# Seventeen of the 39 expert slots placed between the last pair's attention steps, and the projections split into a query step and a key step

## The edit

The 17 slots whose tiles are sure to be full when six pairs have been routed (2 x 1,536 rows in 8 experts) become early slots. The last iterations, from SA of the last pair (number 7) on, are written out as one list, `FINAL`, in which the steps of the early slots (`MOE`) stand between the attention and routing steps; other PSUM banks are used there for CA of pair 7 (`last_home`). The slot table is computed in two parts: 13 operations for the early slots after six pairs, four that keep what was used, and 14 for the other 22 slots after the last pair. Every projection is split into `project` (query side) and `project_keys`, and every `spread_terms` into a query part and `spread_keys`; for CA of pair 7 the key steps stand among the steps of pair 6. The first layer's weights move into the space of SA's `km`, the second layer's into that of SA's `qm`, each by one DMA. The early warm-up of Gelu is gone. Slot steps keep their work per slot.

```diff
+def full_tiles_at_least(tokens):
+    return -(-(TOPK * tokens - EXPERTS * (P - 1)) // P)
...
+    KNOWN = PAIRS - 2
+    EARLY = full_tiles_at_least(KNOWN * 2 * P)
+    LATE = SLOTS - EARLY
...
-        w1 = SA.pt_all[:, :].rearrange("p (e f) -> p e f", e=EXPERTS)
-        w2 = CA.pt_all[:, :].rearrange("p (e c d) -> p e c d", e=EXPERTS, c=FC)
+        w1 = SA.over_km[:, 0:EXPERTS * F].rearrange("p (e f) -> p e f", e=EXPERTS)
+        w2 = SA.over_qm[:, :].rearrange("p (e c d) -> p e c d", e=EXPERTS, c=FC)
...
+        RING = EARLY
+        xs = [SA.pt_all[:, v * ROW:v * ROW + ROW] for v in range(RING)]
...
-        w1_now = [CA.us[v][:, 0, :] for v in range(2)]
+        w1_now = [SA.pt_all[:, RING * ROW + v * F:RING * ROW + v * F + F] for v in range(2)]
...
+        FINAL = [
+            (SA, "scores", 2, 7), (MOE, "bias_columns", 0, 0), (CA, "turn_heads", 1, 5), (CA, "spread_keys", 0, 6),
+            (CA, "norm", 1, 5), (SA, "weights", 0, 7), (CA, "spread_keys", 1, 6), (SA, "scores", 3, 7),
+            (RT, "route", 0, 5), (RT, "gate", 0, 5), (CA, "values", 0, 6), (RT, "choose", 0, 5),
+            (SA, "weights", 1, 7), (SA, "mix", 0, 7), (CA, "spread_terms", 0, 6), (CA, "spread_terms", 1, 6),
+            (SA, "shift", 1, 7), (RT, "second", 0, 5), (SA, "restore", 0, 7), (MOE, "first_layer", 0, 0),
+            (CA, "scores", 0, 6), (CA, "turn_context", 0, 7), (CA, "scores", 1, 6), (MOE, "second_layer", 0, 0),
+            (SA, "weights", 2, 7), (SA, "mix", 1, 7), (RT, "place", 0, 5), (SA, "weights", 3, 7),
+            (CA, "shift", 0, 6), (RT, "number", 0, 5), (CA, "scores", 2, 6), (SA, "mix", 2, 7),
+            (SA, "restore", 1, 7), (MOE, "count", 0, 0), (CA, "scores", 3, 6), (SA, "mix", 3, 7),
+            (SA, "turn_heads", 0, 7), (CA, "weights", 0, 6), (CA, "shift", 1, 6), (MOE, "table", 0, 0),
+            (CA, "mix", 0, 6), (SA, "restore", 2, 7), (MOE, "rows", 0, 0), (SA, "restore", 3, 7),
+            (CA, "weights", 1, 6), (SA, "norm", 0, 7), (SA, "turn_heads", 1, 7), (CA, "project_keys", 0, 7),
+            (MOE, "rows", 0, 1), (CA, "restore", 0, 6), (SA, "norm", 1, 7), (MOE, "rows", 0, 2),
+            (CA, "weights", 2, 6), (MOE, "rows", 0, 3), (MOE, "rows", 0, 4), (CA, "mix", 1, 6),
+            (CA, "weights", 3, 6), (CA, "mix", 2, 6), (CA, "turn", 0, 7), (CA, "restore", 1, 6), (MOE, "rows", 0, 5),
+            (CA, "spread_keys", 0, 7), (CA, "spread_keys", 1, 7), (MOE, "slot_turn", 0, 0), (CA, "turn_heads", 0, 6),
+            (CA, "project", 0, 7), (CA, "norm", 0, 6), (CA, "mix", 3, 6), (MOE, "slot_hidden", 0, 0),
+            (MOE, "slot_turn", 0, 1), (CA, "values", 0, 7), (CA, "restore", 2, 6), (CA, "restore", 3, 6),
+            (MOE, "slot_turn", 0, 2), (MOE, "slot_hidden", 0, 1), (MOE, "slot_output", 0, 0),
+            (MOE, "slot_turn", 0, 3), (CA, "turn_heads", 1, 6), (CA, "spread_terms", 0, 7),
+            (MOE, "slot_hidden", 0, 2), (CA, "norm", 1, 6), (CA, "spread_terms", 1, 7), (MOE, "slot_output", 0, 1),
+            (MOE, "slot_turn", 0, 4), (RT, "route", 0, 6), (RT, "gate", 0, 6), (CA, "scores", 0, 7),
+            (MOE, "slot_hidden", 0, 3), (MOE, "slot_output", 0, 2), (CA, "scores", 1, 7), (RT, "fill", 0, 6),
+            (CA, "shift", 0, 7), (RT, "choose", 0, 6), (MOE, "slot_turn", 0, 5), (MOE, "slot_output", 0, 3),
+            (MOE, "slot_hidden", 0, 4), (MOE, "rows", 0, 6), (MOE, "slot_hidden", 0, 5), (MOE, "rows", 0, 7),
+            (CA, "scores", 2, 7), (CA, "scores", 3, 7), (CA, "weights", 0, 7), (CA, "shift", 1, 7),
+            (RT, "second", 0, 6), (MOE, "slot_turn", 0, 6), (CA, "mix", 0, 7), (MOE, "slot_output", 0, 4),
+            (RT, "place", 0, 6), (CA, "weights", 1, 7), (RT, "number", 0, 6), (CA, "weights", 2, 7),
+            (CA, "restore", 0, 7), (MOE, "slot_output", 0, 5), (MOE, "rows", 0, 8), (CA, "weights", 3, 7),
+            (MOE, "slot_hidden", 0, 6), (CA, "mix", 1, 7), (MOE, "slot_turn", 0, 7), (CA, "mix", 2, 7),
+            (MOE, "rows", 0, 9), (CA, "mix", 3, 7), (MOE, "slot_turn", 0, 8), (CA, "restore", 1, 7),
+            (CA, "restore", 2, 7), (MOE, "slot_hidden", 0, 7), (MOE, "slot_output", 0, 6), (CA, "restore", 3, 7),
+            (CA, "turn_heads", 0, 7), (MOE, "slot_hidden", 0, 8), (CA, "turn_heads", 1, 7), (MOE, "rows", 0, 10),
+            (MOE, "slot_turn", 0, 9), (CA, "norm", 0, 7), (CA, "norm", 1, 7), (MOE, "slot_output", 0, 7),
+            (MOE, "slot_hidden", 0, 9), (MOE, "slot_turn", 0, 10), (MOE, "slot_output", 0, 8), (RT, "route", 0, 7),
+            (RT, "gate", 0, 7), (RT, "fill", 0, 7), (MOE, "rows", 0, 11), (MOE, "slot_turn", 0, 11),
+            (MOE, "slot_hidden", 0, 10), (MOE, "slot_turn", 0, 12), (MOE, "rows", 0, 12), (RT, "choose", 0, 7),
+            (MOE, "slot_hidden", 0, 11), (RT, "second", 0, 7), (MOE, "rows", 0, 13), (MOE, "slot_turn", 0, 13),
+            (MOE, "slot_output", 0, 9), (RT, "place", 0, 7), (MOE, "slot_hidden", 0, 12), (RT, "number", 0, 7),
+            (MOE, "slot_output", 0, 10), (MOE, "count", 0, 1), (MOE, "slot_turn", 0, 14),
+            (MOE, "slot_hidden", 0, 13), (MOE, "rows", 0, 14), (MOE, "table", 0, 1), (MOE, "slot_output", 0, 11),
+            (MOE, "slot_turn", 0, 15), (MOE, "rows", 0, 15), (MOE, "slot_hidden", 0, 14),
+            (MOE, "slot_output", 0, 12), (MOE, "slot_turn", 0, 16), (MOE, "slot_output", 0, 13),
+            (MOE, "rows", 0, 16), (MOE, "slot_hidden", 0, 15), (MOE, "slot_output", 0, 14),
+            (MOE, "slot_hidden", 0, 16), (MOE, "slot_output", 0, 15), (MOE, "slot_output", 0, 16)]
...
-        FIRST_ITERATION, LAST_ITERATION = -max(o[3] for o in ORDER), PAIRS - 1 - min(o[3] for o in ORDER)
-        def iterations(steps, begin=lambda i: None):
-            for i in range(FIRST_ITERATION, LAST_ITERATION + 1):
-                begin(i)
+        FIRST_ITERATION = -max(o[3] for o in ORDER)
+        def iterations(steps):
+            for i in range(FIRST_ITERATION, PAIRS - 1):
                 iteration(i, steps)
+            for k, step, u, p in FINAL:
+                if step in steps:
+                    steps[step](k, p, u)
+        def slot_bank(n):
+            return (6, (0, 0) if n % 2 == 0 else (3, 3), 7) if n < EARLY else (6 + (n - EARLY) % 2, (0, 1) if n % 2 == 0 else (2, 3), 4 + n % 2)
         def slots(*stages):
...
-            def late_weights(i):
-                if i == PAIRS + 1:
+            def first_layer(k, n, u):
+                sp.wait_ge(SA.s_s1_ps, PAIRS * 8)
+                sp.dma_start(w1, moe["w1"].rearrange("e d f -> d e f")).then_inc(s_w1, 16)
+            def second_layer(k, n, u):
+                sp.wait_ge(SA.s_s2_ps, PAIRS * 8)
+                sp.dma_start(w2.rearrange("p e c d -> p (e c) d"), moe["w2"].rearrange("e (c f) d -> f (e c) d", c=FC)).then_inc(s_weights, 16)
+            def load(n):
+                row = sp.value_load(slot_row_i[0:1, n:n + 1], min_val=0, max_val=(EXPERTS + 1) * T_ALL - P)
+                if n >= RING:
+                    scattered(sp, n - RING)
+                if n >= AHEAD:
+                    sp.wait_ge(s_xst_ps, n - AHEAD + 1)
+                sp.dma_start(xs[n % RING], dispatched[bass.ds(row, P), :]).then_inc(s_xs[n % AHEAD], 16)
+            def rows(k, n, u):
+                if n == 0:
+                    sp.wait_ge(s_table, EARLY_OPS)
+                    sp.wait_ge(r.s_disp, KNOWN * 4 * 16)
                     sp.wait_ge(SA.s_u_ps, PAIRS * 4)
-                    for e in range(EXPERTS):
-                        sp.dma_start(w1[:, e], moe["w1"][e]).then_inc(s_w1, 16)
-            iterations({"fill": fill, "turn": turn, "spread_terms": spread_terms}, late_weights)
-            sp.wait_ge(SA.s_t_ps, PAIRS * 4)
-            sp.wait_ge(CA.s_u_ps, PAIRS * 4)
-            for e in range(EXPERTS):
-                sp.dma_start(w2[:, e], moe["w2"][e].rearrange("(c f) d -> f c d", c=FC)).then_inc(s_weights, 16)
+                    sp.wait_ge(SA.s_t_ps, PAIRS * 4)
+                load(n)
+            iterations({"fill": fill, "turn": turn, "fetch": fetch, "spread_keys": spread_keys, "spread_terms": spread_terms, "first_layer": first_layer, "second_layer": second_layer, "rows": rows})
             sp.wait_ge(s_spare, 16)
-            sp.wait_ge(s_table, TABLE_OPS)
+            sp.wait_ge(s_table, EARLY_OPS + KEPT_OPS + LATE_OPS)
             sp.wait_ge(r.s_disp, PAIRS * 4 * 16)
-            def load(n):
-                v = n % AHEAD
-                row = sp.value_load(slot_row_i[0:1, n:n + 1], min_val=0, max_val=(EXPERTS + 1) * T_ALL - P)
-                if n >= AHEAD:
-                    sp.wait_ge(s_scatter[v], n // AHEAD * 16)
-                sp.dma_start(xs[v][:, :], dispatched[bass.ds(row, P), :]).then_inc(s_xs[v], 16)
             slots((load, 0))
...
+            def count(k, n, u):
+                pe.wait_ge(r.s_rt, (KNOWN if n == 0 else PAIRS) * ROUTER_OPS)
+                take(DVE_BANK)
```

(116 more changed lines are left out.)

372 lines of the change are left out of this document (191 added, 181 removed).

## What the kernel has to compute

```python
x = layernorm(x + attn(x, x, x, sa_..., causal=True))
x = layernorm(x + attn(x, encoder_output, encoder_output, ca_..., causal=False))
x = layernorm(x + moe(x, router_w, router_b, e_w1, e_b1, e_w2, e_b2))

def attn(q_in, k_in, v_in, ...):          # 16 heads of 8
    a = softmax(Q @ K.T / sqrt(8))        # masked below the diagonal if causal
    return (a @ V) @ wo + bo

def moe(x, ...):
    topw, topi = top_k(softmax(x @ rw + rb), 2)
    topw = softmax(topw)
    h = gelu(x @ w1[e] + b1[e])           # for each expert e of a token
    return sum over e of combine[e] * (h @ w2[e] + b2[e])
```

## The kernel as it stood

| what | before |
|---|---|
| median of 3 runs | 478.7 us (477.32 to 482.17) |
| the profiled execution's own time | 477.56 us |
| its span in the profile | 475.8 us |
| TensorE matmul (PE) busy | 370.1 us, 78% |
| VectorE (DVE) busy | 306.5 us, 64% |
| ScalarE (ACT) busy | 283.7 us, 60% |
| GpSimd (POOL) busy | 162.5 us, 34% |
| DMA, mean share of 16 engines | 29.4% hardware queue, 2.6% software queue |
| chain that ended last | PE 34%, DVE 27%, issue 12%, DVE queue 7%, ACT 7%, DMA 5% |

### Its profile

The page is one execution under the profiler, slowest core; times in us unless marked ns, Lnnn a source line. Parts: engine busy times, 40 slices in busy tenths (PEclk is TensorE's granted clock), DMA queues, the critical chain, the costliest instruction groups (busy, mean ns, idle before and its releaser), DMA issues.

```text
span 475.8 us, 8890 instructions
## 1 busy us (share of the span) xinstructions
PE 370.1 (78%) x2121; PEld 247.7 (52%) x2121; DVE 306.5 (64%) x1057; ACT 283.7 (60%) x657; POOL 162.5 (34%) x212
## 2 busy tenths in 40 slices
PE   4587699989989999989898998767603999999600
PEld 3234355646546555555456453353302999999600
DVE  6324555777787887788788877555372555555367
ACT  4064379679678678678679679526311555555314
POOL 7323032141431432522522532502220355455522
PEclk9769889999999999999999999975855999999955
DMA  8502132432351351350450450050782122222052
GB/s 249 155 0 45 41 71 54 122 71 47 90 135 33 82 154 23 86 162 7 101 160 3 102 155 9 23 150 12 220 247 50 46 64 64 62 61 56 19 177 88
DMA packets 39370, 41.60 MB, mean 87 GB/s; under 512 B 5018, under 2 KB 32527, under 8 KB 39320
## 3 DMA queue, kind: packets, MB, share of 16 engines
q1 hardware_dynamic: 37048, 36.79, 29.4%
q0 software_dynamic: 2272, 4.24, 2.6%
HBM read 13.66 MB, written 14.79 MB: 60 GB/s over the span
## 4 chain that ended last, share of the span: by engine, by line
PE 34%; DVE 27%; issue 12%; DVEq 7%; ACT 7%; DMA 5%; SPq 3%; POOL 3%; POOLq 0%; ACTq 0%
PE bank L539 7%; PE bank L481 4%; DVEq L990 4%; PE bank L482 4%; PE bank L526 4%; DVE ca_nm L820 3%; PE bank L550 3%; PE bank L507 3%; DVE ca_us L993 3%; PE bank L506 2%; DVE yb L1003 2%; ACT sa_qm L690 2%; SPq L367 2%; DVE sa_nm L820 2%; DMA sa_km<-sa_ku 2%
## 5 line engine op out<-in xcount | busy, mean ns | idle before, releaser
L749 ACT ACTIVATE sa_us<-bank,expert_b 128x128 f32<-128x128 f32 x156 | 44.9, 367 | 47.1 <-PE bank L621 33.0
L1068 POOL TENSOR_SCALAR_AFFINE_SELECT sa_pt<-sa_pt 128x512 f32<-128x512 f32 x64 | 39.0, 636 | 60.2 <-ACT sa_pt L698 60.0
L1100 POOL DMA_INDIRECT results<-sa_us,xs x39 | 41.5, 1064 | 51.2 <-DVE sa_us L1005 47.0
L820 DVE TENSOR_REDUCE sa_nm<-bank 128x4 f32<-128x512 f32 x64 | 41.5, 684 | 14.5 <-PE bank L507 13.9
L621 PE MATMUL bank<-xsT,ca_us 128*128 128x128 f32 x312 | 44.9, 288 | 2.5 <-DVE ca_us L993 1.6
L1091 POOL DMA_INDIRECT dispatched<-r_sent,r_row x32 | 31.8, 994 | 43.2 <-DVE r_sent L946 35.9
L690 ACT CAST sa_qm<-bank 8x512 fp32r<-8x512 f32 x64 | 36.9, 576 | 13.6 <-PE bank L514 11.9
L632 PE MATMUL bank<-ca_pt,sa_us 128*128 x312 | 43.5, 282 | 0.1
L690 ACT CAST ca_qm<-bank 8x512 fp32r<-8x512 f32 x64 | 36.8, 576 | 10.3 <-PE bank L514 9.2
L621 PEld LDWEIGHTS bank<-xsT,ca_us 128*128 128x128 f32 x312 | 39.3, 198 | 5.1 <-issue 3.5
L698 ACT ACTIVATE sa_pt<-bank 128x512 f32<-128x512 f32 x64 | 34.8, 596 | 10.0 <-PE bank L526 10.0
(11 more groups left out here) (210 smaller groups left out, 829.7 us busy)
## 6 DMA issues: line engine op xcount, KB each, us to landing
dispatched<-filler SPq DMA_DIRECT2D x17, 520.0 KB, 4.5
sa_km<-sa_ku SPq DMA_DIRECT2D x32, 128.0 KB, 2.4
sa_qm<-sa_qu SPq DMA_DIRECT2D x32, 96.0 KB
ca_qm<-ca_qu SPq DMA_DIRECT2D x32, 96.0 KB
xs<-dispatched SPq DMA_DIRECT2D x39, 65.0 KB
ca_km<-ca_ku SPq DMA_DIRECT2D x32, 77.0 KB, 2.1
sa_pt<-in_e_w SPq DMA_DIRECT2D x8, 256.0 KB, 4.8
ca_pt<-in_e_w SPq DMA_DIRECT2D x8, 256.0 KB, 5.7
```

What stands on the lines that cost most here:

```text
L749: act.activation(hid[b][:, c, :], bank[2 * b + c // 2][:, P * (c % 2):P * (c % 2) + P], ACT.Gelu, bias=b1[:, bass.ds(expert * FC + c, 1)]) ...
L820: dve.tensor_reduce(k.nm[:, u, g, :], bank[home[k, "scores", u][g % 2]][:, :].rearrange("q (j n) -> q j n", j=J)[:, :, 0:k.keys], AX.X, AL ...
L1068: pool.affine_select(out=blockg, in_=blockg, compare_op=ALU.is_ge, fill=0.0, base=0, pattern=[[0, J], [1, P]], channel_multiplier=-1).then ...
L1100: pool.indirect_dma_start(out=results, out_offset=bass.IndirectOffsetOnAxis(ap=xs[v][:, P:P + 1].bitcast(I32), axis=0), in_=ys[v], in_offs ...
```

## Expected

The prediction took a dependent chain to bound the stretch before the slot loop, and TensorE the loop. Its terms, -34.7 + 6 + 8 + 5 - 4 - 3 = -23 us, gave 455 us, likely between 440 and 469 us.

## Timing with the edit

New time over old: 0.9617, so faster.

The kernel takes 461.19 us (median of 4 runs, 458.75 to 462.89), the one before beside it 479.0 us: a ratio of 0.9617, 95% interval 0.9549 to 0.9685. That is faster by 18 us; the forecast was 455 us. The profiled execution has a span of 460.1 us.

What follows compares the result with a forecast made beforehand.

Steps and rivals of the forecast that it cites:

- 34.7 us for the slots: In the slot loop: taking out 17 slots at 2.04 us each saves 34.7 us on the path that sets the end.
- 3 us for a clock that stays up: A TensorE that stays busy in the stretch before the slot loop should keep its clock, saving some 3 us.
- 6 + 8 us for TensorE that is short and queues that go in order: Before the loop: TensorE's free time is 6 us too little; slot steps ahead of attention steps delay the chain 8 us.
- 5 us for table loads: Alternating Exp and Gelu adds 10.2 us of table loads on ScalarE, of which half is counted.
- 4 us for the key side: First scores of pair 7, which waited for `ca_km` until 317.6 us, can start about 4 us sooner.
- The forecast rival: Early slots stall the chain 2.04 us each, plus all loads and 10 us of queue waits: 499 us; slower by over 1% 0.05.

## Review

### Why the prediction was right, and what its sum had wrong

**The main cause.** The kernel is 18 us faster (0.9617, 461.19 us) because 17 of 39 slots, bound by TensorE at 2.04 us each, left the loop that sets the end, and came back into the stretch between the last pair's self-attention and that loop, where TensorE waited for a dependent chain; they pay two thirds of their price there. The loop became 38.2 us shorter and started 18.6 us later. With no slot between the attention steps and all else of the change in place the kernel took 469.75 us (0.9847); so the slots bring 11.0 us and the rest of the change 7.3.

**Right: the loop.** 34.7 us for the slots and 3 us for a clock that stays up were forecast together as 37.7 us; 38.2 were measured. That the 3 us fit so well is luck: 1.4 us lie in the first two slots, which ran at a low clock before, and the rest in slots that follow each other every 1.99 us instead of 2.08, at a clock of 1.00 in both loops from there on, for a reason that was not tried; 1.7 us of the 38.2 are there without any slot moved. Before, the granted clock was 0.50 to 0.84 from 310 to 362 us, where TensorE was busy for 24.1 of 52.6 us, and the loop's first first layer took 2.04 us, which is the half level, 1.2 GHz, against 1.13 later; after, the clock is 1.00 from 310 to 362 us. The Trainium skill, "TensorE: Matmul & The Clock Gate", section "Part 1: The HAM clock gate", says that the gate on this clock has been seen at only two levels, half and full; the two durations of the same eight matmuls, nearly two to one, agree.

**Wrong size: 6 + 8 us for TensorE that is short and queues that go in order.** The step took the 28.6 us in which TensorE was not busy as free, charged the slots what does not fit into them, and added 8 us. Measured, the late loop starts 23.3 us later with the slots than without them (133.5 us behind the last pair's SA transposes instead of 110.2), 9 us more than those 14: 13.0 us have come by the last pair's last output projection, 4.6 more by the count for the table, 5.7 more by the loop. Idle time in a chain of dependent steps is not a store to draw from: a chain step whose input arrives while a slot's matmuls are in TensorE's queue waits for them, and idle time before or after does not help it. The chain of the kernel after runs through slot matmuls (L748 first layer, L761 second layer) between the last pair's shift (L641) and its mix (L666), the steps behind its scores; L839 is ScalarE's Exp, with the load of its table (start, us, what):

```profile
329.42 0.33 PE bank L641
...
330.79 1.15 PE bank L761 x8
331.95 0.91 PE bank L748 x8
...
335.19 0.90 ACT L839
...
336.49 0.60 ACT ca_pt L839
...
337.52 1.17 PE bank L666 x4
338.69 1.10 PE bank L761 x8
```

That TensorE's time costs this much shows in a kernel that multiplied the early slots' second layer twice: 18 us of matmuls more, no other engine's work, and the loop started 11.9 us later, the time 470.9 us. That is 0.66 us per us of added matmul (0.74 by the 16.1 us for which the trace has them busy), and 0.67 per us of slot.

It is not TensorE's time alone. Of some 41 us of slot work on that chain from 311 us to the late loop, 27 are TensorE's and 10 VectorE's. In the last routing, 0.5 us passed between two of VectorE's steps (here L1051 and L1065) when no slot stood between; now it is 2.3 us, as VectorE's queue holds copies for two slots there (L1157 copies a slot's weights):

```profile
360.23 0.18 DVE r_by_expert L1051
...
361.61 0.16 DVE sa_pt L1157
...
362.21 0.42 DVE sa_pt L1157
...
362.74 0.18 DVE r_by_token L1065
```

How much of the 23.3 us would go with these copies alone was not tried.

**Wrong: 5 us for table loads.** Half of eight extra loads, 10.2 us in all, was put on the chain. With Identity in place of the early slots' Gelu, which takes all eight out, the kernel took 460.5 us (0.9634 against 0.9617): nothing, within some 3 us. Each load took 1.28 us in the trace, and only one stands on the chain between 311 us and the late loop, with 0.90 us (at 335.19 above). The Trainium skill, "ScalarE: Activation LUTs", section "What ACT_TABLE_LOAD costs", gives 1283 ns for the load, with which the trace agrees, and some 1380 ns more of drain; here the next operation began 0.01 us after a load (324.90 + 1.28, then 326.19), and a drain ahead of the load isn't seen either, as another load follows an activation by 0.22 us. By the Trainium skill's two figures eight switches would cost about 21 us of ScalarE, an estimate. Whether or not they do, no gain came of taking them out.

**Not settled in size: 4 us for the key side.** The last pair's first scores, which waited for the key side (`ca_km`), were to start 4 us sooner. With no slots in the way they came 0.3 us earlier than in the kernel before; counted from the query projection it is 1.5 us, 9.5 instead of 11.0. With the key steps moved back beside the query steps, and no slots, the kernel took 474.17 us instead of 469.75; by the ratios (0.9878 against 0.9847) that is 1.5 us, and the intervals overlap. In its one trace the first scores waited for `ca_km` again, and came 12.2 us behind the query projection.

**Not foreseen: 4.7 us from the written-out list.** Without any slot between the steps the loop already starts 4.7 us sooner than before (110.2 us behind the SA transposes instead of 114.8). From the query projection to the first scores the last pair took 9.5 us instead of 11.0, from there to the last output projection 19.3 instead of 23.0, and from asking for the first rows to the first first layer 3.3 instead of 5.1, as VectorE now copies a slot's weights right behind its rows. The early key side is in this sum; the last pair also has its own order of steps and its own banks now, and how much of the rest is order and how much banks was not tried.

The sum, from the last pair's SA transposes to the last scatter: -38.2 (loop) + 23.3 (slots in the stretch) - 4.7 (the rest) = -19.6 us, while the medians differ by 17.8. The forecast had -37.7 + 19 - 4 = -22.7. That it came so close is in part luck: 9.3 us too little for the stretch were partly offset by 5 us for loads that cost nothing measurable, while the 4.7 us from the new list stand in place of the 4 for the key side. The forecast rival, that every slot stalls the chain for its whole 2.04 us and the loads as well, for 499 us, was wrong by a third of the slots' price, by all of the loads and by its 10 us of waits.

### What to carry to other kernels

Idle time of an engine inside a dependent chain is worth less than its length: here filler work kept a third of its value, as two thirds of it landed on the chain. Ask for each place, and for each engine that the filler uses, whether a chain step can arrive while the filler is in the queue. Nine slots among attention steps that need TensorE themselves earned some 3.6 us, the eight among the last routing and the table some 7.4; noise could account for the difference. To learn what an engine's time is worth in a stretch, add work to it rather than take it out.

### What was not expected of the hardware

Leaving matmuls out made TensorE slower. With 13.5 us of the early slots' second layer gone (17 x 3 matmuls of 0.265 us), the granted clock from 354 to 372 us fell from 0.91 to 0.64 and the kernel took 459.57 us, the same within noise. It is not one execution's chance: over the whole kernel the clock was 0.904 to 0.921 in its four executions, and 0.937 to 0.951 in the four with the full second layer. Two successive first layers, first without and then with the full second layer:

```profile
360.21 1.06 PE L748 MATMUL bank<-xsT,sa_pt 128*128 128x128 f32 x8
...
362.30 2.05 PE L748 MATMUL bank<-xsT,sa_pt 128*128 128x128 f32 x8
```

```profile
359.78 1.06 PE L748 MATMUL bank<-xsT,sa_pt 128*128 128x128 f32 x8
...
361.87 1.13 PE L748 MATMUL bank<-xsT,sa_pt 128*128 128x128 f32 x8
```

The second takes 2.05 us, the half level, after a wait of TensorE that the full kernel has as well (0.74 and 0.75 us before the transposes at 362.01 and 361.58); what differs is the work just before. Executions also differ by several us before the change acts: in eight of them, with the same code up to there, the last pair's SA transposes began between 250.46 and 256.64 us.
